# Second experts of a decoder kernel: the norm's scale and shift applied by Gelu behind the transposition, weights in six groups

## The chip, the core and the metric

One core of a Trainium2 chip runs the whole kernel as one program. The metric is device time in microseconds. TensorE is called PE in the profile, its weight loads PEld, VectorE DVE, ScalarE ACT, GpSimd POOL and SyncE SP; a q behind a name is that engine's instruction queue, as where it issues a DMA.

## The reference

A decoder with two layers works on x of shape (16, 100, 256). Each layer has attention, cross attention and a mixture of experts, each followed by a layer norm. The last mixture is the part that changes. Each of the 1600 rows goes to 2 of 16 experts:

```python
h = jnp.einsum('nc,ech->neh', x_flat, W1) + b1
h = _layernorm(h, g1, be1)      # (h - mean) * rsqrt(var + eps) * g1 + be1
h = jax.nn.gelu(h, approximate=False)
expert_out = jnp.einsum('neh,eho->neo', h, W2) + b2
```

The two chosen results are weighted, summed, added to x and normalised. Both W are 256 by 256 for each expert, g1 and be1 are 256 long, all float32.

## The kernel before

`gelu_experts` (L2281) is the last stage but one; `combine` follows. Earlier stages have sorted the rows by expert into `xs`, padded so that each of the 40 tiles of 128 rows belongs to one expert. `routes.row` and `routes.expert` tell for each tile where it begins and which expert it has; engines read them into registers.

The stage is a software pipeline that every engine walks by itself through `tiles` (L2321). In step i, TensorE transposes x of tile i+2 (L2383), multiplies tile i+1 by W1 and adds b1 through a two-row product (L2391, L2392), transposes the activated tile i-1 (L2397) and multiplies tile i-2 by W2, with b2 (L2404, L2405). VectorE takes the sums of tile i+1 (`bn_stats`, L2451), its mean and variance, and for tile i subtracts and scales (`hn`, L2455), multiplies by g1 (`hg`, L2463) and adds be1 (`hb`, L2471). GpSimd computes 1/sqrt (L2364). ScalarE copies the transposed x out of PSUM (L2415), copies the transposed activations of tile i-1 out (`hT`, L2419), applies Gelu to tile i (`ha`, L2423) and copies y of tile i-2 out (L2428). Steps run from -2 (from -4 on SyncE) to 41, in a loop of four steps per turn from step 6 on. Waits are on semaphores through `need`.

All weights are fetched once, into SBUF. ScalarE issues these DMAs before anything else, in five groups of experts (0, 1, 2 to 3, 4 to 7, 8 to 15), for each w1, the copies of g1 and be1 on all 128 partitions (`gb`), and w2 (L2429 to L2432). SyncE issues the identity and the biases, then in each step the load of x of tile i+4 (L2341) and the store of y of tile i-2 (L2347). Between them, in steps -1 to 2, stand the calls of `release` (L2331), which waits for a group and raises `w_ready` once per expert; TensorE waits for `w_ready` of its tile's expert. In step 2 SyncE releases groups 3 and 4.

VectorE also computes the tables for `combine`: the weights in step 2, the result rows in step 4 (L2443 to L2446). ScalarE computes their exponentials behind its DMA issues.

Of the kernel before, what the change touches and what calls it, by code (L numbers as in the profile page):

```python
# [22 lines left out]
F32 = mybir.dt.float32  # L23
# [2257 lines left out]
def gelu_experts(nc, dram, routes, bd, xs, ys):  # L2281
# [11 lines left out]
    gb = st.sb("gb", [P, 2, E1, F1])  # L2293
    b1, b2 = (st.sb(n, [2, E1, F1], F32R) for n in ("b1", "b2"))
    GROUPS = ((0, 1), (1, 2), (2, 4), (4, 8), (8, 16))
# [11 lines left out]
    hn = st.sb("hn", [P, F1])  # L2307
    hg = st.sb("hg", [P, F1])
    hb = [st.sb(f"hb{k}", [P, F1]) for k in both]
    ha = [st.sb(f"ha{k}", [P, F1]) for k in both]  # L2310
# [7 lines left out]
    s = {n: st.sem(n) for n in ("w_in", "b_in", "w_ready", "half", "xT_ps", "xT_sb", "h_ps", "stat", "mv", "ve", "rstd", "hn", "hg", "hb", "ha", "hT_ps", "hT_sb", "y_ps", "y_sb")}  # L2318
# [5 lines left out]
    with st.block() as block:  # L2324
        @block.sync
        def _(sp):
            sp.dma_start(ident[:, :], dram["ident"]).then_inc(s["w_in"], 16)
            for n, t in enumerate((b1, b2)):
                sp.dma_start(t[:, :, :].bitcast(F32), bd[n]).then_inc(s["b_in"], 16)

            def release(g):  # L2331
                sp.wait_ge(landed_group[g], 48)
                for e in range(*GROUPS[g]):
                    sp.sem_inc(s["w_ready"], 1)

            def body(at):
                i = at.i
                if at.on(4):
                    row = sp.value_load(routes.row[0:1, bass.ds(i + 4, 1)], min_val=0, max_val=SPARE)
                    need(sp, s["xT_ps"], i + 1)  # L2340
                    sp.dma_start(x[at.slot(4)][:, :], xs[bass.ds(row, P), :]).then_inc(x_landed[at.slot(4)], 16)  # L2341
                if isinstance(i, int) and i in (-1, 0, 1, 2):
                    for g in {-1: (0,), 0: (1,), 1: (2,), 2: (3, 4)}[i]:
                        release(g)
                if at.on(-2):
                    need(sp, s["y_sb"], i - 1)
                    sp.dma_start(ys[i - 2], y[at.slot(-2)][:, :]).then_inc(stored[at.slot(-2)], 16)  # L2347
            tiles(sp, body, 4)
            for k in ring:
                sp.wait_ge(stored[k], 16 * (T // 4))  # L2350
# [17 lines left out]
        def _(pe):  # L2368
# [4 lines left out]
            def body(at):  # L2373
# [19 lines left out]
                if at.on(-1):  # L2393
                    need(pe, s["ha"], i)
                    need(pe, s["hT_sb"], i - 1)
                    for c in range(KC):
                        done = pe.transpose(ps_t[:, c * P:(c + 1) * P], ha[at.slot(-1, 2)][:, c * P:(c + 1) * P], ident[:, :])  # L2397
                    done.then_inc(s["hT_ps"], 1)
# [10 lines left out]
        def _(act):  # L2409
            def body(at):  # L2410
                i = at.i
                if at.on(2):
                    need(act, s["xT_ps"], i + 3)
                    need(act, s["h_ps"], i + 1)
                    act.activation(xT[at.slot(2, 2)][:, :, :], ps_x[:, 0:D].rearrange("p (c n) -> p c n", c=KC), ACT.Copy).then_inc(s["xT_sb"], 1)  # L2415
                if at.on(-1):
                    need(act, s["hT_ps"], i)
                    need(act, s["y_ps"], i - 3)
                    act.activation(hT[at.slot(-1, 2)][:, :, :], ps_t[:, 0:F1].rearrange("p (c n) -> p c n", c=KC), ACT.Copy).then_inc(s["hT_sb"], 1)  # L2419
                if at.on(0):  # L2420
                    need(act, s["hb"], i + 1)
                    need(act, s["hT_ps"], i - 1)
                    act.activation(ha[at.slot(0, 2)][:, :], hb[at.slot(0, 2)][:, :], ACT.Gelu).then_inc(s["ha"], 1)  # L2423
# [5 lines left out]
            for g, (e0, e1) in enumerate(GROUPS):  # L2429
                act.dma_start(w1[:, e0:e1, :, :], dram["ff1_w1"][:, e0:e1]).then_inc(landed_group[g], 16)  # L2430
                act.dma_start(gb[:, :, e0:e1, :], dram["ff1_gb"][:, :, e0:e1]).then_inc(landed_group[g], 16)
                act.dma_start(w2[:, e0:e1, :, :], dram["ff1_w2"][:, e0:e1]).then_inc(landed_group[g], 16)  # L2432
            tables.exponentials(act)
# [3 lines left out]
        def _(dve):  # L2437
            tables.differences(dve)

            def body(at):  # L2440
# [11 lines left out]
                if at.on(0):  # L2452
                    need(dve, s["rstd"], i + 1)
                    need(dve, s["hg"], i)
                    dve.tensor_scalar(hn[:, :], ps_h[at.slot(0, 2)][:, 0:F1], mv[at.slot(0, 2)][:, 0:1], rstd[at.slot(0, 2)][:, 0:1], ALU.subtract, ALU.mult).then_inc(s["hn"], 1)  # L2455
# [4 lines left out]
                if at.on(0):  # L2460
                    need(dve, s["hn"], i + 1)
                    need(dve, s["hb"], i)
                    dve.tensor_tensor(hg[:, :], hn[:, :], gb[:, 0, expert, :], ALU.mult).then_inc(s["hg"], 1)  # L2463
# [4 lines left out]
                if at.on(0):  # L2468
                    need(dve, s["hg"], i + 1)
                    need(dve, s["ha"], i - 1)  # L2470
                    dve.tensor_tensor(hb[at.slot(0, 2)][:, :], hg[:, :], gb[:, 1, expert, :], ALU.add).then_inc(s["hb"], 1)  # L2471
# [114 lines left out]
def layout(inputs):  # L2586
# [65 lines left out]
    t["ff1_gb"] = np.broadcast_to(np.stack([a["L1_ffn_g1"], a["L1_ffn_be1"]])[None], (P, 2, E1, F1))  # L2652
# [14 lines left out]
```

## Time and profile before

| what | value |
|---|---|
| median of 3 runs | 1585.46 us (1585.33 to 1586.87) |
| the profiled execution, its own time | 1589.83 us |
| its span in the trace | 1588.2 us |
| TensorE busy over the span | 1312.2 us (83%) |
| VectorE, ScalarE, GpSimd busy | 967.5, 608.0, 830.1 us |
| DMA, mean over the span | 120 GB/s |
| mean granted clock of TensorE | 0.909 |

All rows come from the one profiled execution, and times in them count from the start of its span. The share of busy time is a mean over stages with different limits; what matters for this change is the stretch of the stage, from about 1353 to 1525 us. The granted clock is a share of 2.4 GHz: 1.00 is 2.4 GHz and 0.50 is 1.2 GHz.

### The profile page before, as it was taken

The page shows a single profiled execution, that of the slowest core. Times are in us where ns is not written, and L with a number is a line of the kernel's source. Part 1 is how long each engine was busy: PE and PEld are TensorE (multiplying, and loading weights), DVE is VectorE, ACT ScalarE, POOL GpSimd, SP SyncE. Part 2 cuts the span into 40 slices and gives each one's busy share as a digit, 9 for nine tenths or more (in the row PEclk, how much of TensorE's full clock was granted, in tenths as well). Part 3 has the DMA queues.
Part 4 walks back from the last instruction along what each step waited for, and adds up shares of the span by engine and source line. Part 5 has one row for each costly group of instructions (what it writes and reads, how often), then busy time and mean ns, then how long its engine had stood idle before and what let it go on. Part 6 is the DMA issues. An engine that isn't in the chain of part 4 may idle for free. (4 is left out here: it accounts for less than half of the span.)

```text
span 1588.2 us, 37438 instructions
## 1 busy us (share of the span) xinstructions
PE 1312.2 (83%) x11474; PEld 1110.4 (70%) x11475; DVE 967.5 (61%) x3120; ACT 608.0 (38%) x1397; POOL 830.1 (52%) x860
## 2 busy tenths in 40 slices
PE   7999969999988289999999588699989994589920
PEld 6888848888877168787888587589888893356610
DVE  2777745777766554333444388567879884345536
ACT  1444425555444122222222298254444441134310
POOL 1522447777754346666650378576767743112256
PEclk7999989999998589999999799899999996689965
DMA  3100156666672531242100232576666642822223
GB/s 110 39 23 18 31 151 185 178 182 178 168 205 62 199 148 36 106 157 108 36 26 24 81 103 68 145 206 185 184 168 177 170 103 82 343 72 76 76 83 103
DMA packets 123559, 190.31 MB, mean 120 GB/s; under 512 B 36718, under 2 KB 108062, under 8 KB 120862
## 3 DMA queue, kind: packets, MB, share of 16 engines
q1 hardware_dynamic: 102306, 105.55, 23.3%
q10 hardware_dynamic: 11632, 46.74, 10.4%
q0 software_dynamic: 9488, 36.35, 6.7%
q8 instruction: 71, 1.16, 0.3%
q14 instruction: 62, 0.51, 0.1%
HBM read 133.88 MB, written 57.80 MB: 121 GB/s over the span
## 5 line engine op out<-in xcount | busy, mean ns | idle before, releaser
L1261 ACT ACTIVATE xa_m_pT<-xa_m_ps_t 121x400 f32<-121x400 f32 (+1 forms) x384 | 180.7, 504 | 196.5 <-PE xa_m_ps_t L1142 192.1
L1142 PE MATMUL xa_m_ps_t<-xa_qs,xa_ks 112*121 112x200 f32 (+1 forms) x768 | 158.1, 312 | 11.1 <-POOL xa_qs L1070 9.1
L1123 PE MATMUL xa_m_ps_s<-xa_ks,xa_qs 96*100 96x362 f32 x512 | 137.2, 350 | 33.6 <-PEq L155 21.2
L1070 POOL TENSOR_TENSOR xa_qs<-xa_m_nzT,xa_w_pick 16x800 fp32r<-16x800 f32 x64 | 98.7, 1543 | 103.5 <-ACT xa_m_nzT L1249 67.8
L1142 PEld LDWEIGHTS xa_m_ps_t<-xa_qs,xa_ks 112*121 112x121 f32 (+1 forms) x768 | 129.9, 191 | 23.3 <-issue 7.9
L1303 DVE TENSOR_REDUCE xa_m_nmx<-xa_m_ps_s 100x2 f32<-100x722 f32 x128 | 115.0, 905 | 49.3 <-PE xa_m_ps_s L1123 47.7
L1311 DVE CUSTOM_DVE_ANT_0 xa_m_junk<-xa_m_ps_s,xa_mb 100x361 bf16<-100x361 f32 x256 | 125.4, 530 | 11.8 <-issue 11.7
L1885 DVE TENSOR_TENSOR ff_h<-ff_ps_u,ff_rg 128x512 f32<-128x512 f32 x64 | 44.3, 692 | 119.9 <-PE ff_ps_u L1803 77.5
L1833 PE MATMUL ff_ps_y<-w_split,ff_hT_hi 128*128 x256 | 99.3, 420 | 7.0 <-DVE ff_hT_lo L1889 5.2
L1108 POOL DMA_INDIRECT xs<-xa_m_xo,r_slot x64 | 65.8, 1028 | 74.1 <-DVE r_slot L1406 64.3
L2364 POOL TENSOR_TENSOR ff_rstd<-ff_ve,ff_minus_half 128x1 f32<-128x1 f32 x40 | 30.6, 766 | 130.7 <-DVE ff_ve L2467 130.7
L1123 PEld LDWEIGHTS xa_m_ps_s<-xa_ks,xa_qs 96*100 96x100 f32 x512 | 73.5, 171 | 36.1 <-issue 34.7
L1858 ACT ACTIVATE ff_hT_hi<-ff_ps_h 128x512 fp32r<-128x512 f32 x64 | 38.4, 599 | 145.4 <-PE ff_ps_h L1812 145.4
L1803 PE MATMUL ff_ps_g<-w_split,ff_xT_hi 128*128 x256 | 85.4, 415 | 5.1 <-POOL w_split L1705 3.9
L1803 PE MATMUL ff_ps_u<-w_split,ff_xT_hi 128*128 x256 | 82.8, 405 | 0.0
L1853 ACT ACTIVATE ff_rg<-ff_ps_g 128x512 f32<-128x512 f32 x64 | 38.3, 598 | 103.5 <-PE ff_ps_g L1803 103.5
L1210 PE MATMUL xa_m_ps_o<-xa_m_pT,xa_va 121*32 121x100 f32 (+1 forms) x3072 | 75.7, 255 | 0.4 <-DVE xa_m_y L1339 0.3
L345 POOL TENSOR_TENSOR sa_rot<-sa_pc,sa_psn 128x300 f32<-128x300 f32 x16 | 13.1, 822 | 113.4 <-DVE sa_psn L613 113.4
L1834 PE MATMUL ff_ps_y<-w_split,ff_hT_lo 128*128 x256 | 72.4, 283 | 0.0
L1140 PE MATMUL xa_m_ps_t<-xa_m_mbT,xa_m_maskid 121*121 121x400 bf16 (+1 forms) x192 | 66.9, 348 | 5.4 <-POOL xa_qs L1070 3.6
L1210 PEld LDWEIGHTS xa_m_ps_o<-xa_m_pT,xa_va 121*32 121x32 f32 (+1 forms) x3072 | 68.6, 112 | 3.7 <-issue 0.7
L1833 PEld LDWEIGHTS ff_ps_y<-w_split,ff_hT_hi 128*128 128x128 f32 x256 | 48.6, 190 | 25.5 <-issue 16.9
(336 smaller groups left out, 3832.6 us busy)
## 6 DMA issues: line engine op xcount, KB each, us to landing
xa_ks<-kd ACTq DMA_DIRECT2D x180, 181.0 KB, 3.6
kd<-xa_kp SPq DMA_DIRECT2D x64, 362.0 KB, 3.6
w_raw<-in_ff_w POOLq DMA_DIRECT2D x4, 3072.0 KB, 10.7
xa_ctx<-in_ctxT SPq DMA_DIRECT2D x32, 361.0 KB, 4.5
xa_qs<-qd SPq DMA_DIRECT2D x192, 50.0 KB, 2.1
ff_x<-xs SPq DMA_DIRECT2D x72, 128.0 KB, 2.0
w_first<-in_ff_w POOLq DMA_DIRECT2D x3, 3072.0 KB, 10.4
ys<-ff_y SPq DMA_DIRECT2D x72, 128.0 KB, 1.7
```

The costliest lines, as they stand in the source:

```text
L1070: pool.tensor_tensor(qs[k][rows, h, :, :, :].rearrange("p r g n -> p (r g) n"), nzT[h][rows, :].unsqueeze(1).to_broadcast([ONES, 8, ROWS]) ...
L1108: pool.indirect_dma_start(xs, bass.IndirectOffsetOnAxis(ap=routes.slot[:, k, i - 3:i - 2], axis=0), xo[at.slot(-3)][:, :], None).then_inc( ...
L1123: done = pe.matmul(ps_s[0:ROWS, 2 * (p % 2) + r, 0:KEYS_EVEN], qs[at.slot(1)][0:PACK, p // 4, r, p % 4, :], ks[k][0:PACK, p, :], start=Tru ...
L1140: pe.matmul(bank, maskid[0:kn, 0:kn], mbT[k][0:kn, c, :].unsqueeze(1).to_broadcast([kn, 4, ROWS]), start=True, stop=False)
L1142: done = pe.matmul(ps_t[0:kn, u % 2, g * 2 * ROWS:(g + 1) * 2 * ROWS], ks[k][0:PACK + ONES, 2 * t + g, k0:k0 + kn], qs[at.slot(0)][0:PACK ...
L1210: done = pe.matmul(ps_o[g * VW:(g + 1) * VW, j * ROWS:(j + 1) * ROWS], va[prv][0:kn, k, h, :], pT[prv][0:kn, h, k, :], start=k == 0, stop= ...
L1261: act.activation(pT[at.slot(0, 2)][0:kn, 4 * t:4 * t + 4, c, :], ps_t[0:kn, u % 2, 0:QUAD].rearrange("p (h n) -> p h n", h=4), ACT.Exp).th ...
L1303: dve.tensor_reduce(nmx[k][:, 2 * p:2 * p + 2], ps_s[0:ROWS, 2 * (p % 2):2 * (p % 2) + 2, 0:KEYS], AX.X, ALU.max, negate=True).then_inc(s[ ...
L1311: done = dve.tensor_tensor_reduce(junk[:, 2 * (p % 2) + r, :], ps_s[0:ROWS, 2 * (p % 2) + r, 0:KEYS], mb[k][:, :], -1.0, -2.0 * MASKED, AL ...
L1803: done = pe.matmul(bank[:, :], xT[nx][par][:, c, :], gu[:, at, nw, m, c, k * HALF:(k + 1) * HALF], start=c == 0 and nx == nw, stop=c == KC ...
L1833: pe.matmul(ps_y[:, :].rearrange("p (n d) -> p n d", n=2), hT[0][:, q, :], down[:, at_post, :, q, :], start=q == 0, stop=False)
L1834: done = pe.matmul(ps_y[:, 0:D], hT[1][:, q, :], down[:, at_post, 0, q, :], start=False, stop=q == FC - 1)
```

## The change

The norm's scale and shift are no longer applied by VectorE. The tile `hn` is transposed as it is; behind the transposition the 256 channels lie on partitions, so g1 and be1 are one number per partition and half tile, and ScalarE's Gelu takes them as its scale and bias while it copies out of PSUM. This takes two Gelus of 128 columns. `hg`, `hb`, `ha` and the Gelu on `hb` go. The host stores g1 and be1 as columns, `[128, 16, 2, 2]`, in place of copies `[128, 2, 16, 256]`. VectorE copies the columns of the tile's expert into a small tile `gbs`, so that ScalarE reads a fixed address.

The weights come in six groups: the last, experts 8 to 15, is split in two. Groups 0 to 2 are issued by ScalarE ahead of its first work, group 3 in its step -2 and groups 4 and 5 in step -1. The identity and the biases move from SyncE's queue to ScalarE's. SyncE releases groups 2 to 5 in step 1, none in step 2.

```diff
-    gb = st.sb("gb", [P, 2, E1, F1])
+    gb = st.sb("gb", [P, E1, 2, KC])
+    gbs = [st.sb(f"gbs{k}", [P, 1, 2, KC]) for k in both]
-    GROUPS = ((0, 1), (1, 2), (2, 4), (4, 8), (8, 16))
+    GROUPS = ((0, 1), (1, 2), (2, 4), (4, 8), (8, 12), (12, 16))
...
-            sp.dma_start(ident[:, :], dram["ident"]).then_inc(s["w_in"], 16)
-            for n, t in enumerate((b1, b2)):
-                sp.dma_start(t[:, :, :].bitcast(F32), bd[n]).then_inc(s["b_in"], 16)
...
-                if isinstance(i, int) and i in (-1, 0, 1, 2):
-                    for g in {-1: (0,), 0: (1,), 1: (2,), 2: (3, 4)}[i]:
+                if isinstance(i, int) and i in (-1, 0, 1):
+                    for g in {-1: (0,), 0: (1,), 1: range(2, len(GROUPS))}[i]:
                         release(g)
...
-                    need(pe, s["ha"], i)
+                    need(pe, s["hn"], i)
                     need(pe, s["hT_sb"], i - 1)
                     for c in range(KC):
-                        done = pe.transpose(ps_t[:, c * P:(c + 1) * P], ha[at.slot(-1, 2)][:, c * P:(c + 1) * P], ident[:, :])
+                        done = pe.transpose(ps_t[:, c * P:(c + 1) * P], hn[at.slot(-1, 2)][:, c * P:(c + 1) * P], ident[:, :])
...
+                if isinstance(i, int) and i in (-2, -1):
+                    for g in {-2: (3,), -1: (4, 5)}[i]:
+                        fetch(g)
                 if at.on(-1):
                     need(act, s["hT_ps"], i)
                     need(act, s["y_ps"], i - 3)
-                    act.activation(hT[at.slot(-1, 2)][:, :, :], ps_t[:, 0:F1].rearrange("p (c n) -> p c n", c=KC), ACT.Copy).then_inc(s["hT_sb"], 1)
-                if at.on(0):
-                    need(act, s["hb"], i + 1)
-                    need(act, s["hT_ps"], i - 1)
-                    act.activation(ha[at.slot(0, 2)][:, :], hb[at.slot(0, 2)][:, :], ACT.Gelu).then_inc(s["ha"], 1)
+                    need(act, s["gbs"], i)
+                    for c in range(KC):
+                        g, b = (gbs[at.slot(-1, 2)][:, 0, n, c:c + 1] for n in both)
+                        done = act.activation(hT[at.slot(-1, 2)][:, c, :], ps_t[:, c * P:(c + 1) * P], ACT.Gelu, scale=g, bias=b)
+                    done.then_inc(s["hT_sb"], 1)
...
-            for g, (e0, e1) in enumerate(GROUPS):
+            def fetch(g):
+                e0, e1 = GROUPS[g]
                 act.dma_start(w1[:, e0:e1, :, :], dram["ff1_w1"][:, e0:e1]).then_inc(landed_group[g], 16)
-                act.dma_start(gb[:, :, e0:e1, :], dram["ff1_gb"][:, :, e0:e1]).then_inc(landed_group[g], 16)
+                if g == 0:
+                    for n, t in enumerate((b1, b2)):
+                        act.dma_start(t[:, :, :].bitcast(F32), bd[n]).then_inc(s["b_in"], 16)
+                    act.dma_start(gb[:, :, :, :], dram["ff1_gb"]).then_inc(s["gb_in"], 16)
                 act.dma_start(w2[:, e0:e1, :, :], dram["ff1_w2"][:, e0:e1]).then_inc(landed_group[g], 16)
+
+            act.dma_start(ident[:, :], dram["ident"]).then_inc(s["w_in"], 16)
+            for g in (0, 1, 2):
+                fetch(g)
...
-                    need(dve, s["hg"], i)
-                    dve.tensor_scalar(hn[:, :], ps_h[at.slot(0, 2)][:, 0:F1], mv[at.slot(0, 2)][:, 0:1], rstd[at.slot(0, 2)][:, 0:1], ALU.subtract, ALU.mult).then_inc(s["hn"], 1)
+                    need(dve, s["hT_ps"], i - 1)
+                    dve.tensor_scalar(hn[at.slot(0, 2)][:, :], ps_h[at.slot(0, 2)][:, 0:F1], mv[at.slot(0, 2)][:, 0:1], rstd[at.slot(0, 2)][:, 0:1], ALU.subtract, ALU.mult).then_inc(s["hn"], 1)
...
-                    need(dve, s["hn"], i + 1)
-                    need(dve, s["hb"], i)
-                    dve.tensor_tensor(hg[:, :], hn[:, :], gb[:, 0, expert, :], ALU.mult).then_inc(s["hg"], 1)
+                    if isinstance(i, int) and i == 0:
+                        dve.wait_ge(s["gb_in"], 16)
+                    need(dve, s["hT_sb"], i - 1)
+                    dve.tensor_copy(gbs[at.slot(0, 2)][:, :, :, :], gb[:, bass.ds(expert, 1), :, :]).then_inc(s["gbs"], 1)
...
-                if at.on(0):
-                    need(dve, s["hg"], i + 1)
-                    need(dve, s["ha"], i - 1)
-                    dve.tensor_tensor(hb[at.slot(0, 2)][:, :], hg[:, :], gb[:, 1, expert, :], ALU.add).then_inc(s["hb"], 1)
```

## Rows read from the trace of the kernel before

**Rows 1.** Waits, stage's stretch: engine line, awaited: us, times, longest.
```profile
SPq L2334 <- DMA ff_w<-in_ff_w: 26.3, 5, 14.7
...
PEld ff_ps_x L2383 <- DMA ff_x<-xs: 8.7, 1, 8.7
```

**Rows 2.** Busy time per stretch; last: granted clock, DMA share, GB/s.
```profile
1360.68:1380.03 19.35, 16.04 (x40) 9.37 (x40) 7.93 (x34) 4.99 (x12) 2.45 (x4) 0.50 1.03 412
...
1395.14:1405.69 10.55, 10.55 (x29) 6.78 (x29) 3.62 (x14) 2.34 (x6) 1.09 (x2) 0.55 0.21 62
1405.69:1512.45 106.76, 101.26 (x441) 65.40 (x441) 58.98 (x218) 42.54 (x126) 24.00 (x32) 1.00 0.24 74
...
1360.00:1362.00 2.00, 0.66 (x2) 0.29 (x2) 0.00 (x0) 0.00 (x0) 0.00 (x0) 0.50 1.03 355
```

**Rows 3.** SyncE's signals of the last group (L2334), durations, first to last start.
```profile
L2334 SPq EVENT_SEMAPHORE  x1: 17/17/17, 1390.9 to 1390.9; - x1
...
L2334 SPq EVENT_SEMAPHORE  x7: 17/17/17, 1391.0 to 1391.8; - x7
```

**Rows 4.** Timeline, head of the stage: start, us, engine, line, operation.
```profile
1352.99 0.37 ACTq L2430 DMA_DIRECT2D ff_w<-in_ff_w  x1
...
1363.48 0.36 ACT L2415 ACTIVATE ff_xT<-ff_ps_x 128x256 f32<-128x256 f32 x1
...
1364.45 2.00 PE L2391 MATMUL ff_ps_h<-ff_w,ff_xT 128*128 x4
...
1380.03 0.69 PE L2383 MATMUL ff_ps_x<-ff_ident,ff_x 128*128 128x128 f32 x2
...
1383.98 0.17 DVE L1618 TENSOR_SCALAR ff_tb_gap<-r_ntf 100x15 f32<-100x15 f32 x1
...
1387.97 0.17 DVE L1625 CAST r_slot<-ff_tb_sm 100x16 int32<-100x16 f32 x1
...
1392.98 0.34 SPq L2341 DMA_DIRECT2D ff_x<-xs  x1
...
1395.14 0.69 PE L2383 MATMUL ff_ps_x<-ff_ident,ff_x 128*128 128x128 f32 x2 [8.50 <-DMA ff_x<-xs]
...
1405.69 0.44 PE L2383 MATMUL ff_ps_x<-ff_ident,ff_x 128*128 128x128 f32 x2
```

**Rows 5.** ScalarE's DMA queue, 1352 to 1395: packets, MB, share.
```profile
q10 hardware_dynamic: 2800, 12.58, 74.1%
```

**Rows 6.** ScalarE's and VectorE's groups: count, busy us, mean ns, idle before.
```profile
L2423 ACT ACTIVATE ff_ha<-ff_hb 128x256 f32<-128x256 f32 x40 | 16.7, 416 | 56.3 <-DVE ff_hb L2471 56.3
...
L2419 ACT ACTIVATE ff_hT<-ff_ps_t 128x256 f32<-128x256 f32 x40 | 15.4, 384 | 34.5 <-PE ff_ps_t L2397 34.5
...
L2160 ACT ACTIVATE rec_decay<-rec_delta,rec_minus_a 128x100 f32<-128x100 f32 x32 | 10.3, 376 | 0.9 <-DVE rec_delta L2264 0.9
...
L2423 ACT ACT_TABLE_LOAD x1 | 1.3, 1283 | 0.0
...
L2463 DVE TENSOR_TENSOR ff_hg<-ff_hn,ff_gb 128x256 f32<-128x256 f32 x40 | 17.0, 425 | 2.1 <-issue 0.4
```

**Rows 7.** Busy time per stretch around two gaps of TensorE; clock third from last.
```profile
466.00:467.00 1.00, 0.07 (x1) 0.10 (x1) 0.00 (x0) 0.00 (x0) 0.44 (x1) 0.52 0.98 252
...
472.00:473.00 1.00, 1.00 (x36) 1.00 (x32) 0.01 (x1) 0.00 (x0) 0.00 (x0) 0.56 0.96 353
...
1391.00:1392.00 1.00, 0.00 (x0) 0.00 (x0) 0.00 (x0) 0.56 (x2) 0.24 (x1) 0.53 0.00 0
```

**Rows 8.** Timeline of TensorE, first work behind a gap in an earlier stage.
```profile
466.93 0.90 PE L1123 MATMUL xa_m_ps_s<-xa_ks,xa_qs 96*100 96x362 f32 x2 [5.21 <-issue]
```

**Rows 9.** Timeline of TensorE at the end of the stage.
```profile
1515.01 0.44 PE L2397 MATMUL ff_ps_t<-ff_ident,ff_ha 128*128 128x128 f32 x2 [1.01 <-ACT ff_ha L2423]
...
1517.12 0.51 PE L2397 MATMUL ff_ps_t<-ff_ident,ff_ha 128*128 128x128 f32 x2 [0.48 <-ACT ff_ha L2423]
...
1521.34 0.38 PE L2405 MATMUL ff_ps_y<-ff_b,ff_ones_r 2*128 x1
```

More of the change, by code:

```diff
@@ L2306, in gelu_experts @@
     tick = st.sb("tick", [P, 1])
[L2307 to L2310, printed above, removed]
+    hn = [st.sb(f"hn{k}", [P, F1]) for k in both]
     hT = [st.sb(f"hT{k}", [P, KC, P]) for k in both]
@@ L2317, in gelu_experts @@
     landed_group = [st.sem(f"w_landed{g}") for g in range(len(GROUPS))]
-    s = {n: st.sem(n) for n in ("w_in", "b_in", "w_ready", "half", "xT_ps", "xT_sb", "h_ps", "stat", "mv", "ve", "rstd", "hn", "hg", "hb", "ha", "hT_ps", "hT_sb", "y_ps", "y_sb")}
+    s = {n: st.sem(n) for n in ("w_in", "b_in", "gb_in", "w_ready", "half", "xT_ps", "xT_sb", "h_ps", "stat", "mv", "ve", "rstd", "hn", "gbs", "hT_ps", "hT_sb", "y_ps", "y_sb")}
     x_landed, stored = ([st.sem(f"{n}{k}") for k in ring] for n in ("x_landed", "stored"))
@@ L2326, in _ @@
         def _(sp):
-            sp.dma_start(ident[:, :], dram["ident"]).then_inc(s["w_in"], 16)
-            for n, t in enumerate((b1, b2)):
-                sp.dma_start(t[:, :, :].bitcast(F32), bd[n]).then_inc(s["b_in"], 16)
             def release(g):
-                sp.wait_ge(landed_group[g], 48)
+                sp.wait_ge(landed_group[g], 32)
                 for e in range(*GROUPS[g]):
@@ L2651, in layout @@
         t[f"ff1_b{n}"] = a[f"L1_ffn_b{n}"][None]
-    t["ff1_gb"] = np.broadcast_to(np.stack([a["L1_ffn_g1"], a["L1_ffn_be1"]])[None], (P, 2, E1, F1))
+    t["ff1_gb"] = np.stack([a["L1_ffn_g1"], a["L1_ffn_be1"]], axis=1).reshape(E1, 2, KC, P).transpose(3, 0, 1, 2)
     return {k: np.ascontiguousarray(v) for k, v in t.items()}
```

## The prediction

> **What bounds the kernel now.** The change touches only the second expert stage, 1353 to 1525 us of the profile, so I read that stretch. First the table of waits: TensorE is held by a transfer once after it has started, 8.7 us for rows of x, and SyncE stood 26.3 us in all for weights, 14.7 us of that for the last group [rows 1]. Then the stretches. From 1405.69 to 1512.45 TensorE is busy 101.26 of 106.76 us at the full clock, while VectorE has 58.98 and ScalarE 42.54 us of work [rows 2]: TensorE's own order sets the pace, 32 steps at 3.34 us each. The waits of ScalarE and VectorE there cost nothing. What is lost is lost at the head. Before 1380 TensorE works at half clock (1.2 GHz) beside full DMA engines, 412 GB/s, and the steps after the stall begin at half clock again [rows 2].
>
> Why is x late? SyncE issues both the loads of x and the signals that weights have landed, in one order. In step 2 it waits for the last groups; the first of the last eight signals is at 1390.9, the last at 1391.8 [rows 3]. Only then come the store of y 0 and the load of x 7, issued at 1392.98. TensorE, which needs x 7 to open step 5, goes on at 1395.14, 2.16 us after that issue, and opens step 7 at 1405.69 [rows 4]. So the head is bound by the last byte of weights. The granted clock in steps 5 and 6 makes it worse: two steps take 10.55 us where 6.7 are the rule.
>
> **Bytes.** The copies of scale and shift (P x 2 x 16 x 256 floats) are 4.19 MB of the 12.58 MB that ScalarE's queue moves [rows 5]; the new tensor has 0.03 MB. The last group, 8 experts, is 6.29 MB and SyncE waited 14.7 us for it [rows 1], 0.428 MB per us. So 4.16 MB less is 9.7 us. In step 1 instead of 2 SyncE goes into the wait with one load of x less ahead of it, 0.13 MB, 0.3 us. Landing moves from 1390.9 to 1380.9. The last group sends four signals, not eight, so 0.4 us instead of 0.9: SyncE is free at 1381.3.
>
> **The new queue positions.** All remaining groups are now waited for in step 1, so x 6, not x 7, is behind the wait, and with it the stores of y; TensorE waits for x 6 in step 4. SyncE needs the row's register, about 0.7 us, then issues: 1382.0. With 2.16 us to use [rows 4], step 4 opens at 1384.1.
>
> **Where TensorE is by then.** SyncE loses three issues ahead of x 0 (identity and two biases), 1 us. ScalarE has 10 issues ahead of its first work, not 15; its last issue ended 10.0 us after the first, so ten take about 6.5 us [rows 4]; with the exponentials behind them the first xT is ready near 1360.3, not 1363.84. The first product then starts at 1360.3 to 1361, not 1364.45; I take 1360.3. Group 3 (2 issues) lies ahead of xT 1 and groups 4 and 5 (4 issues) ahead of xT 2: 1.3 and 2.7 us, under the first two products, 2.6 us each at half clock with the transposes between; without that cover they would push the start back by as much, still inside the wait that follows. From first product to step 3 took 15.6 us [rows 4]: now 1375.9. Step 3 takes 3.5 us if the clock has risen, 5.7 if not. TensorE is ready for x 6 at 1379.4 to 1381.6 and stands 2.5 to 4.7 us. The earlier start itself is worth nothing; the wait for x 6 swallows it.
>
> VectorE's result tables, 1383.98 to 1388.14, lay under the stall of before [rows 4]. Now they come in step 4, after step 3's vectors, near 1379.5 to 1383.7, again under the stall and the first half-clock product. Without that cover the product of tile 6, which needs hn 4, would wait about 2.6 us.
>
> **The clock.** It fell inside waits about as long as this one. In a gap of 5.21 us of another stage it stood at 0.52 in the last microsecond and rose only after 472.0, over 5 us into the work that began at 466.93; in the stall of this stage, which began at 1386.64, it fell right after 1391, 4.4 us in [rows 7, 8]. I therefore take a fall: step 4 runs at half clock, 5.67 us as step 5 did, then two steps at 3.34: step 7 opens at 1384.1 + 5.7 + 6.7 = 1396.5. Against 1405.69 that is **-9.2 us**. Bounds: -7.7 if the low clock lasts 9.5 us as in this stage (5.7 + 4.9 + 3.3), -11.6 if it never falls.
>
> **The steady part.** TensorE's instructions are the same in number, form and order; hn takes the place of ha. Two vector operations of 0.425 us [rows 6] leave VectorE and one copy of four columns comes, near 0.17 us as the last small cast of the tables [rows 4]. ScalarE loses a 256-column Gelu (0.416) and a copy (0.384), and gets two Gelus of 128 columns with both operands per partition. The nearest row is Exp on 100 columns with one such operand, 0.376 [rows 6]; 0.38 and 0.60 are my bounds, 0.45 my value, the pair 0.9 us. ScalarE keeps about 1.65 us per 3.34 us step. The next transposition may overwrite ps_t only when the pair is done, and has 2.6 us. Cost nothing, cover 1.7 us; I keep 0 to +0.5 us in all. The Trainium skill (ScalarE: Activation LUTs, What ACT_TABLE_LOAD costs) speaks against a lighter ScalarE: each per-partition operand adds about 93 ns and each instruction has a fixed part. By that page the pair is 0.84 us, slightly more than the 0.80 us removed; the sum stays.
>
> **The end.** At the end TensorE has no products of tile h to hide behind: it waited 1.01 us and 0.48 us for Gelu before the last transpositions, its clock fell, and the last product ended at 1521.72 [rows 9]. Now transposition 38 need not wait, 39 waits for hn 39 (ready near 1515.3), then y 38 and y 39 follow, 1.6 us each: end near 1518.5, 3.2 us sooner; with the clock falling anyway 2 us. I take **-2.7 us**.
>
> **Sum.** -9.2 - 2.7 = -11.9 us. The profiled execution took 1589.83 us (span 1588.2), so 1577.9 there. The median of the runs is 1585.46, 4.4 us below that execution; the difference is carried over whole: **1573.6 us**.
>
> **The rivals.**
> 1. The weights flow more slowly. They now come in more and smaller pieces, and the stretch with small pieces moved only 355 GB/s [rows 2]. At that rate the last 6.3 MB take 17.7 us, not 14.7: landing 3 us later, -8.9 in all, 1576.6. For it: issues are also split by ScalarE's work. Against: pieces of 0.5 to 1 MB are not that small, and the whole stretch from 1360.68 held 412 GB/s with such pieces in it [rows 2]. The Trainium skill (DMA: Bandwidth & Descriptors, Measured) has 341 GB/s for 1 MB and 425 for 16 MB; by it 6.3 MB would take 18.4 us, 0.7 us more. Chance 0.16.
> 2. The clock holds or the wait is short: -14.3, 1571.2. For it the gap may be only 2.5 us; against it both falls [rows 7]. Chance 0.15.
> 3. The change gives nothing at the head: landing stays at 1390.9, because what paces it is not bytes. Then x 6 comes at 1394.0, three steps cost 13.9 us, +2.2 and the end's -2.7: 1585.0. Against: 0.428 MB per us is the rate of the whole full stretch. Chance 0.06.
> 4. Slower: ScalarE becomes the bound. If the table of Gelu has to be loaded again after each Copy, two loads of 1.283 us a tile [rows 6] make 1.65 + 2.57 = 4.2 us a step against 3.34, +30 us over 35 steps, 1604. It decides from 3.7 us a step on. Against: Copy and Gelu alternate over 40 tiles now with a single load [rows 6]. Chance 0.03.
>
> My forecast has 0.58, and 0.02 are left for something else.
>
> **Numbers.** A change of 0.2%, 3.2 us, is about what this kernel's measurement can tell from none. Faster: 0.58 + 0.16 + 0.15 and 0.01 of the rest, 0.90; within: 0.06; slower: 0.03 and 0.01 of the rest, 0.04. The range holds the forecast with its bounds (-7.7 and -11.6 at the head, -2 and -3.2 at the end: 1570.7 to 1575.8), and rivals 1 and 2 with a margin of some 2.5 us for a landing earlier or later: 1568.5 to 1579.
>
> **What would show it.** Last signal of weights near 1381; one wait of TensorE for x in step 4, 2.5 to 5 us, then half clock for one to two steps; step 7 near 1396.5; from there to the last product of h 106 to 107 us, as before; ScalarE's pair near 0.9 us and one table load for Gelu; last y some 12 us sooner. Wrong it is if the last signal comes after 1386, if steps take other than 3.34 us, or if a wait for hn stands in step 5.

## The result, and the profile of the changed kernel

The changed kernel takes 1564.29 us (median of 4 runs, 1559.61 to 1567.37) beside 1585.39 us for the kernel before on the same chip (4 runs, 1582.93 to 1586.87). The ratio is 0.9871, with a 95% interval of 0.9848 to 0.9894. That is 21.1 us less. The forecast was 11.9 us less, and 1564.29 lies below its range. The profiled execution took 1562.95 us (span 1561.3).

The second expert stage begins at slightly different places in different executions: the POOL instruction that opens it stands at 1352.98 us in the trace of before and at 1348.81 in that of after. So I compare times from the start of the stage:

| from the stage's start, us | before | after | forecast for after |
|---|---|---|---|
| last signal that weights have landed | 38.8 | 28.6 | 28.3 |
| TensorE's wait for x is over | 42.2 (step 5) | 31.8 (step 4) | 31.1 (step 4) |
| step 7 opens | 52.7 | 43.0 | 43.5 |
| last product of h, and so the 32 steps between | 159.5, 106.8 | 140.3, 97.3 | 106.8 between |
| last product of y, and so the end part | 168.7, 9.3 | 146.3, 6.0 | 6.6 for the end part |
| first operation of the next stage | 172.2 | 149.8 | |

The stage is 22.4 us shorter: 9.7 at the head, 9.4 in the steady part, 3.3 at the end. The head and the end came as forecast. The steady part is the surprise: there 106.8 us were forecast to stay as they were.

The waits of after, 1355 to 1510 us (engine, line, awaited: us, times, longest), answer to [rows 1]:

```profile
PEld ff_ps_x L2379 <- DMA ff_x<-xs: 9.2, 1, 9.2
...
SPq L2328 <- DMA ff_w<-in_ff_w: 21.1, 6, 5.6
```

There is still one long wait for x, and SyncE still stands for weights, with no single wait over 5.6 us. The stretches of after (length; busy time and count of PE, PEld, DVE, ACT, POOL; granted clock, DMA share, GB/s) answer to [rows 2]:

```profile
1354.92:1371.70 16.78, 14.93 (x53) 9.14 (x53) 7.41 (x41) 6.27 (x14) 2.49 (x5) 0.82 1.00 397
1371.70:1380.65 8.95, 0.00 (x0) 0.00 (x1) 3.40 (x11) 0.38 (x1) 0.28 (x1) 0.66 0.53 201
1380.65:1391.80 11.15, 11.15 (x42) 7.43 (x42) 3.50 (x18) 4.33 (x11) 1.20 (x3) 0.82 0.26 72
1391.80:1489.12 97.32, 97.32 (x441) 65.12 (x440) 36.16 (x186) 48.90 (x125) 17.48 (x32) 1.00 0.26 82
1489.12:1495.14 6.02, 6.02 (x27) 3.90 (x26) 1.79 (x8) 3.55 (x9) 0.55 (x1) 1.00 0.20 66
```

In the fourth row TensorE is never idle: 97.32 us busy of 97.32. In [rows 2] it had the same 441 instructions at the same full clock, but 101.26 busy us in 106.76. Over the 32 steps that is 3.04 us a step, not 3.34. (From one transposition of x to the next it is 3.09 us in every step of after, and 3.40 on average in before; the last of the 32 steps transposes no x and is shorter.) ScalarE has more work than before (48.90 against 42.54) and VectorE less (36.16 against 58.98). The last row is the end: the clock holds and nothing waits. The timeline of after answers to [rows 4] and [rows 9]:

```profile
1378.47 0.35 SPq L2335 DMA_DIRECT2D ff_x<-xs  x1
...
1380.65 0.69 PE L2379 MATMUL ff_ps_x<-ff_ident,ff_x 128*128 128x128 f32 x2 [8.96 <-DMA ff_x<-xs]
...
1391.81 0.44 PE L2379 MATMUL ff_ps_x<-ff_ident,ff_x 128*128 128x128 f32 x2
...
1492.15 0.44 PE L2393 MATMUL ff_ps_t<-ff_ident,ff_hn 128*128 128x128 f32 x2
```

From the issue of x 6 to TensorE it is 2.18 us; in before it was 2.16. SyncE's signals of the last group in after answer to [rows 3]:

```profile
L2328 SPq EVENT_SEMAPHORE  x4: 17/17/17, 1377.2 to 1377.4; - x4
```

ScalarE's DMA queue in after, 1345 to 1385 us (packets, MB, share), answers to [rows 5], and ScalarE's new groups to [rows 6]:

```profile
q10 hardware_dynamic: 2024, 8.55, 55.1%
```
```profile
L2421 ACT ACTIVATE ff_hT<-ff_ps_t,ff_gbs 128x128 f32<-128x128 f32 x80 | 32.3, 453 | 46.7 <-PE ff_ps_t L2393 46.7
L2421 ACT ACT_TABLE_LOAD x1 | 1.3, 1283 | 0.4 <-DVE ff_gbs L2471 0.4
```

8.55 MB instead of 12.58, one table load, and 32.3 us of ScalarE for 40 tiles: the pair of Gelus costs 0.81 us, a little less than my 0.9.

**Where the steady part's gain comes from.** I had read [rows 2] as TensorE pacing itself. It left 5.5 us idle there, and these rows of before, from the table of waits over 1405 to 1512 us, say where (us, times, longest):

```profile
PEld ff_ps_x L2383 <- issue: 8.1, 15, 0.8
PE ff_ps_x L2383 <- issue: 5.2, 14, 0.7
```

The two rows are the same gaps, seen once on the weight loads and once on the products: fourteen times the array was idle ahead of the transposition of x, 5.2 of the 5.5 us, and awaited nothing that the profile shows: "issue". After has no such row. The timeline of two neighbouring steps of before shows a step without and a step with the gap:

```profile
1439.83 0.42 ACT L2423 ACTIVATE ff_ha<-ff_hb 128x256 f32<-128x256 f32 x1 [1.29 <-DVE ff_hb L2471]
1440.77 0.20 PEld L2397 LDWEIGHTS ff_ps_t<-ff_ident,ff_ha 128*128 128x128 f32 x2
1442.90 0.20 PEld L2383 LDWEIGHTS ff_ps_x<-ff_ident,ff_x 128*128 128x128 f32 x2 [0.71 <-issue]
1442.93 0.42 ACT L2423 ACTIVATE ff_ha<-ff_hb 128x256 f32<-128x256 f32 x1 [1.29 <-DVE ff_hb L2471]
1444.73 0.20 PEld L2397 LDWEIGHTS ff_ps_t<-ff_ident,ff_ha 128*128 128x128 f32 x2
1446.28 0.20 PEld L2383 LDWEIGHTS ff_ps_x<-ff_ident,ff_x 128*128 128x128 f32 x2
```

In the first step the Gelu ends at 1440.25 and its transposition starts 0.52 us later, and the next transposition of x has a gap of 0.71. In the second the Gelu ends 1.38 us ahead of its transposition (1443.35 to 1444.73), and there is no gap. What stands between is on TensorE's sequencer: rows PEldq, where the semaphore waits, branches and register loads of its program stand, while the products run on the array (rows PE). Its own instructions between the Gelu and the transposition of x are these: the end of a wait (L64 is the helper `need`), the branch of the loop (L110), and the two register loads of the experts at the head of a step, each with an assertion on the loaded value:

```profile
L64 PEldq EVENT_SEMAPHORE  x1: 51/51/51, 1440.3 to 1440.3; - x1
...
L110 PEldq COMPARE_BRANCH  x1: 208/208/208, 1440.9 to 1440.9; - x1
...
L2376 PEldq TENSOR_LOAD <-r_expert x1: 344/344/344, 1441.3 to 1441.3; - x1
...
L2378 PEldq TENSOR_LOAD <-r_expert x1: 304/304/304, 1442.1 to 1442.1; - x1
...
L2378 PEldq SEQ_ASSERT  x1: 18/18/18, 1442.6 to 1442.6; - x1
```

The wait ends at 1440.3, with the Gelu (1440.25). From the first load to the last assertion is 1.3 us, and 0.3 us later the transposition starts: it could not start sooner. The step without a gap has that assertion at 1445.7, 0.6 us ahead of its transposition at 1446.28. In after it is at 1434.2, 0.9 us ahead:

```profile
L2374 PEldq SEQ_ASSERT  x1: 18/18/18, 1434.2 to 1434.2; - x1
...
1435.10 0.20 PEld L2379 LDWEIGHTS ff_ps_x<-ff_ident,ff_x 128*128 128x128 f32 x2
```

So **theory A**, as the expectations below call it: in before the sequencer stood at its wait for `ha`, and only after it could it run on to the next step's loads. The array had queued work and was busy, so the wait cost nothing where it stood; its price came a moment later, when the loads lay open. In after the transposition awaits `hn`, which the product with W1 of the same step has already awaited (it is done 2.1 us ahead of its transposition, 1434.55 to 1436.65), so the wait holds nothing and the sequencer stays ahead. The rivals: VectorE's heavy work in the same stretch (**theory D**), and the weights' new order.

The whole stretch of before fits theory A, with one addition. Ahead of each of the fourteen gaps, of 0.17 to 0.65 us, the Gelu ended 0.32 to 0.72 us before its transposition; leads of 0.84 us and more left no gap, and one lead of 0.52 left none either. The size of a gap does not follow from the lead alone: the seven gaps of 0.44 us and more all stand in the first step of a turn of the loop, every fourth step, where the sequencer also has the loop's branch. From the end of the wait to the first load it took 1.0 us there (1440.3 to 1441.3) and 0.6 us at the small gap two steps later (1447.5 to 1448.1). After has the branch too (1435.8), and no gap.

The gaps hold all of the gain, not only the 5.5 us that show as idle. The products behind a gap start later after the transposition of x, and take longer, than in a step without one:

```profile
1439.22 0.44 PE L2383 MATMUL ff_ps_x<-ff_ident,ff_x 128*128 128x128 f32 x2
1439.50 1.03 PE L2391 MATMUL ff_ps_h<-ff_w,ff_xT 128*128 x4
...
1442.91 0.43 PE L2383 MATMUL ff_ps_x<-ff_ident,ff_x 128*128 128x128 f32 x2 [0.52 <-issue]
1443.37 1.12 PE L2391 MATMUL ff_ps_h<-ff_w,ff_xT 128*128 x4
```

A turn of four steps takes 13.66 us on average in before and 12.37 in after. Of these 1.3 us some 0.75 show as idle; the rest stands as busy right at the gaps, where neighbouring instructions no longer overlap.

### The profile page after: what moved, and what is told of

Its sections match the earlier page's. It is cut to its first block and busy times, and to the rows that moved or that the text cites. A ratio compares the mean times of both kernels' runs of the same rounds, so it can differ in the third digit from the quotient of the medians.

```text
span 1561.3 us, 37267 instructions
## 1 busy us (share of the span) xinstructions
PE 1292.6 (83%) x11474; PEld 1099.0 (70%) x11475; DVE 937.4 (60%) x3080; ACT 615.3 (39%) x1397; POOL 822.4 (53%) x860
## 3 DMA queue, kind: packets, MB, share of 16 engines
q10 hardware_dynamic: 10856, 42.71, 10.1%
## 5 line engine op out<-in xcount | busy, mean ns | idle before, releaser
L2360 POOL TENSOR_TENSOR ff_rstd<-ff_ve,ff_minus_half 128x1 f32<-128x1 f32 x40 | 22.0, 550 | 119.6 <-DVE ff_ve L2475 119.6
L2458 DVE BATCH_NORM_STATS2 ff_stat<-ff_ps_h 128x6 f32<-128x256 f32 x40 | 17.3, 432 | 88.6 <-PE ff_ps_h L2388 88.2
```

## The experiments

**One half of the change alone: the norm.** The changed kernel with before's five groups, its queue positions and its steps of release.

```diff
...
-    GROUPS = ((0, 1), (1, 2), (2, 4), (4, 8), (8, 12), (12, 16))
+    GROUPS = ((0, 1), (1, 2), (2, 4), (4, 8), (8, 16))
...
-                    for g in {-1: (0,), 0: (1,), 1: range(2, len(GROUPS))}[i]:
+                    for g in {-1: (0,), 0: (1,), 1: (2,), 2: (3, 4)}[i]:
...
-            for g in (0, 1, 2):
+            for g in range(5):
                 fetch(g)
...
```

> The kernel after, with the five groups, the queue positions and the steps of release of the kernel before; only the norm's part of the change is in. Theory A (late Gelu held TensorE's sequencer): the 32 steps from step 7 to the last product of tile h take 97 to 98 us, as after, not 106.8, and no idle time stands before the transpositions of x. Rival B (the shorter steps come from the new order of weights): 106 to 107 us. Head: the bytes are gone here too, so the last signal of weights comes 28.5 to 29.5 us behind the stage's start (before 38.8, after 28.6), and TensorE waits for x 7 in step 5, not x 6 in step 4; step 7 opens about 40 us behind the start (before 52.7, after 43.0). In all 22 to 26 us faster than before by A, 13 to 16 by B.

1565.68 us (4 runs), ratio 0.9888 (0.9837 to 0.9939). The last signal comes 30.2 us into the stage (28.5 to 29.5 expected), step 7 opens at 43.7 (about 40 expected), and the stretch with the 32 steps is, in the columns of [rows 2]:

```profile
1391.52:1488.85 97.33, 97.33 (x441) 65.11 (x441) 36.16 (x186) 48.90 (x125) 17.44 (x32) 1.00 0.26 82
```

All three gains are in this half: 9.0 us at the head, 9.4 in the steps, 3.3 at the end. The bytes set the landing; their order moves it by 1.6 us at most. By the medians this half alone is 18.9 us faster than before; 22 to 26 were expected. The price of VectorE's result tables without their cover shows here too, in the head of this kernel's timeline:

```profile
1383.94 1.78 PE L2391 MATMUL ff_ps_h<-ff_w,ff_xT 128*128 x4 [2.11 <-DVE ff_hn L2460]
```

**The other half alone: the weights.** Before's norm and copies, with six groups, the new positions and the new steps of release.

```diff
...
-                    for g in {-1: (0,), 0: (1,), 1: (2,), 2: (3, 4)}[i]:
+                    for g in {-1: (0,), 0: (1,), 1: range(2, len(GROUPS))}[i]:
...
+                if isinstance(i, int) and i in (-2, -1):
+                    for g in {-2: (3,), -1: (4, 5)}[i]:
+                        fetch(g)
...
```

> The kernel before with the six groups, queue positions and steps of release of the kernel after; scale and shift still come as copies, 4.19 MB more, and VectorE applies them. Theory A: steps from 7 on stay at 106 to 107 us for 32. By the byte count the last signal is still 38 to 39 us behind the start, TensorE waits for x 6 in step 4 and opens step 7 52 to 54 us behind the start: no gain or up to 2 us lost, in all within 3 us of before. If queue positions are worth something by themselves (rival), the head is 5 us or more shorter.

1587.84 us (10 runs), ratio 1.0021 (0.9999 to 1.0043): no change that the interval tells from none, and 3.3 us worse by the medians. The last signal is at 39.2, as in before, but step 7 opens at 57.2, later than in before (52.7) and than the 52 to 54 expected. The 32 steps have their gaps (first row), and ScalarE's timeline shows what the new positions cost while four megabytes more are queued:

```profile
1406.11:1513.33 107.22, 101.32 (x441) 65.39 (x441) 59.36 (x220) 42.59 (x126) 24.26 (x32) 1.00 0.23 74
```
```profile
1360.82 3.25 ACTq L2434 DMA_DIRECT2D ff_gb<-in_ff_gb  x1
1364.11 2.83 ACTq L2435 DMA_DIRECT2D ff_w<-in_ff_w  x1
1367.04 0.38 ACT L2411 ACTIVATE ff_xT<-ff_ps_x 128x256 f32<-128x256 f32 x1 [8.69 <-issue]
```

Two issues took 3.25 and 2.83 us instead of 0.37 [rows 4], and ScalarE's copy of xT behind them was late; TensorE waited 4.8 us for it. The Trainium skill (DMA: Bandwidth & Descriptors, Issuing engines are not separate DMA queues) says that issuing from several engines saves only issue time, which is usually small relative to the DMA itself; these two rows are an exception, as 1.05 MB take about 2.5 us at the 412 GB/s of [rows 2] (an estimate).

**Theory A on the kernel before.** One register load moved from the head of the step to behind the product of h; nothing else.

```diff
-                if at.on(-2):
-                    past = pe.value_load(routes.expert[0:1, bass.ds(i - 2, 1)], min_val=0, max_val=E1 - 1)
...
                     pe.matmul(ps_h[at.slot(1, 2)][:, 0:F1], ones_r[:, :], b1[:, expert, :], start=False, stop=True).then_inc(s["h_ps"], 1)
+                if at.on(-2):
+                    past = pe.value_load(routes.expert[0:1, bass.ds(i - 2, 1)], min_val=0, max_val=E1 - 1)
```

> The kernel before with one edit on TensorE: the register load of the expert of tile i-2 stands behind the product of tile i+1, ahead of the wait for Gelu, not at the head of the step. Theory A: the gaps of 0.4 to 0.85 us before the transpositions of x are two register loads of some 0.6 us each that TensorE's sequencer can begin only after Gelu's signal has let it past; with one of them moved ahead of that wait the gaps go or shrink to under 0.2 us, and the 32 steps take 98 to 101 us, not 106.8: 6 to 9 us faster in all. Rival C (the load on VectorE and ScalarE, or something in memory, slows the steps): no change.

1574.97 us (10 runs), ratio 0.995 (0.9924 to 0.9976), and the 32 steps:

```profile
1400.83:1499.23 98.40, 98.40 (x441) 65.29 (x441) 59.34 (x220) 42.46 (x126) 24.53 (x32) 1.00 0.25 81
```

The idle gaps are gone and 8.4 us of the 9.4 are back, with VectorE's and ScalarE's work untouched. The Gelu still ends only 0.31 to 0.73 us ahead of its transposition, as late as ahead of the gaps of before; what changed is that one load less lies behind it.

**Theory A from the other side.** The changed kernel, in which TensorE again awaits ScalarE: a Copy of hn into ha, and the transposition reads ha. First early, behind the hT of the same step.

```diff
...
-                    need(pe, s["hn"], i)
+                    need(pe, s["ha"], i)
...
+                if at.on(0):
+                    need(act, s["hn"], i + 1)
+                    need(act, s["hT_ps"], i - 1)
+                    act.activation(ha[at.slot(0, 2)][:, :], hn[at.slot(0, 2)][:, :], ACT.Copy).then_inc(s["ha"], 1)
...
```

> The kernel after with a ScalarE copy of hn, 256 columns, in the place where Gelu stood before, and TensorE transposes that copy; the two Gelus behind the transposition stay. VectorE's two operations stay out. Theory A: what counts is how late the awaited signal comes. The copy ends about 1 us earlier in the step than Gelu did before, as hg and hb are missing, so a part of the gaps comes back: 32 steps take 98 to 103 us, not 97.3, where steps have a gap the signal is under 0.6 us ahead of the transposition. Rival D (the two VectorE operations themselves cost the time): 97 to 98 us. ScalarE gets 2.0 us of work per 3.1 us step.

1566.21 us (4 runs), ratio 0.9889 (0.9851 to 0.9926); 32 steps in 97.34 us. The expected partial return of the gaps did not come. Its timeline gives the reason:

```profile
1430.04 0.41 ACT L2427 ACTIVATE ff_ha<-ff_hn 128x256 f32<-128x256 f32 x1
1431.96 0.44 PE L2394 MATMUL ff_ps_t<-ff_ident,ff_ha 128*128 128x128 f32 x2
```

The copy ends 1.5 us ahead of the transposition (1.37 at the least over the steps read). That is above the 0.84 us from which on leads left no gap in before. So it isn't the awaited engine that matters, but how late its signal is. The next kernel makes it late.

**The same copy, late.** It stands now behind the xT of the following step; otherwise the same.

```diff
...
+                if at.on(-1):
+                    need(act, s["hn"], i)
+                    need(act, s["hT_ps"], i - 2)
+                    act.activation(ha[at.slot(-1, 2)][:, :], hn[at.slot(-1, 2)][:, :], ACT.Copy).then_inc(s["ha"], 1)
```

> The kernel of e4 (after, with a ScalarE copy of hn that TensorE transposes) with the copy one place later in ScalarE's order: behind the copy of x of the next step, so that it ends about 0.2 to 0.5 us ahead of the transposition that awaits it, as Gelu did before in its late steps (0.3 to 0.5 us). The same operations as e4, and VectorE's two operations stay out. Theory A (the late signal holds TensorE's sequencer, whose register loads then lie open): gaps of 0.3 to 0.7 us stand before the transpositions of x in most steps, 32 steps take 104 to 118 us. Theory D (the work of VectorE's two operations): 97 to 98 us, as e4.

One run, 1576.75 us. The 32 steps, one step of the timeline, and the sequencer's last instruction ahead of x:

```profile
1392.21:1501.28 109.07, 103.77 (x440) 65.91 (x441) 36.17 (x186) 58.55 (x157) 17.03 (x32) 1.00 0.24 74
```
```profile
1441.45 0.41 ACT L2419 ACTIVATE ff_ha<-ff_hn 128x256 f32<-128x256 f32 x1
1442.34 0.20 PEld L2394 LDWEIGHTS ff_ps_t<-ff_ident,ff_ha 128*128 128x128 f32 x2
1444.51 0.20 PEld L2380 LDWEIGHTS ff_ps_x<-ff_ident,ff_x 128*128 128x128 f32 x2 [0.75 <-issue]
```
```profile
L2375 PEldq SEQ_ASSERT  x1: 18/18/18, 1444.2 to 1444.2; - x1
```

The copy ends 0.48 us ahead of its transposition (0.43 to 0.56 over the steps read), and the gap of before is back, 0.75 us, right behind the assertion at 1444.2. The steps take 109.07 us, more than before's 106.76, with VectorE's light load. With the same instructions in the same number as the kernel above, the later copy alone makes 11.7 us. The step shown is again the first of a turn of the loop.

**VectorE's work excluded.** The kernel before with its two vector operations kept, whose results nothing uses: the Gelu reads hn, so scale and shift are left out of the result. `hn` gets two buffers, as in the changed kernel, and VectorE's `hn` awaits `ha` and `hg` of a step earlier (not shown).

```diff
-    hn = st.sb("hn", [P, F1])
+    hn = [st.sb(f"hn{k}", [P, F1]) for k in both]
...
-                    need(act, s["hb"], i + 1)
+                    need(act, s["hn"], i + 1)
                     need(act, s["hT_ps"], i - 1)
-                    act.activation(ha[at.slot(0, 2)][:, :], hb[at.slot(0, 2)][:, :], ACT.Gelu).then_inc(s["ha"], 1)
+                    act.activation(ha[at.slot(0, 2)][:, :], hn[at.slot(0, 2)][:, :], ACT.Gelu).then_inc(s["ha"], 1)
...
```

> The kernel before, but Gelu reads hn; VectorE still computes hg and hb, whose result nobody reads, so scale and shift of the norm are left out of the result. VectorE has all its work, ScalarE too; only the chain to Gelu is two operations shorter. Theory A: Gelu's signal is about 1 us ahead of the transposition in every step, no gaps, 32 steps in 97 to 99 us. Theory D: 106 to 107 us as before. The head stays as before: last signal near 39 us behind the start.

```profile
1409.17:1506.51 97.34, 97.34 (x441) 65.13 (x441) 59.19 (x220) 48.70 (x125) 25.26 (x32) 1.00 0.26 82
```

VectorE is busy 59.19 us, as in before, and the 32 steps take 97.34: theory D falls. The Gelu now ends 1.57 to 1.66 us ahead of its transposition. The stage is 13.5 us shorter than before's, 9.4 of that in these steps. The one time, 1581.20 us, says less than the stage: in this execution the stage began at 1357.83, 4.9 us later than in before, with the same code ahead of it.

**What is left at the head.** After's 8.95 us wait is for x 6, whose load stands in SyncE's queue behind all signals of weights. The releases are spread so that no load of x that is needed soon is behind them.

```diff
-                if isinstance(i, int) and i in (-1, 0, 1):
-                    for g in {-1: (0,), 0: (1,), 1: range(2, len(GROUPS))}[i]:
+                if isinstance(i, int) and i in (-1, 0, 1, 2, 4, 5):
+                    for g in {-1: (0,), 0: (1,), 1: (2,), 2: (3,), 4: (4,), 5: (5,)}[i]:
```

> The kernel after with the groups released one by one: group 2 in SyncE's step 1, 3 in step 2, 4 in step 4, 5 in step 5. Theory H (TensorE's 9.0 us wait is SyncE's position in its queue, not the DMA engines): loads of x 6 to x 8 go out ahead of the last waits, the wait for x is under 2 us; but VectorE's result tables in step 4 have lost their cover and the product of tile 6 waits 2 to 3 us for hn 4, as in e1 (2.1 us). Step 7 opens 33 to 37 us behind the start, not 43.0: 5 to 9 us faster than after. Rival (the loads of x are late because the DMA engines are full): the wait for x stays at 5 us or more.

1555.91 us (4 runs), ratio 0.9825 (0.9797 to 0.9853). Step 7 opens 39.8 us into the stage, not 43.0; 33 to 37 were expected. The wait for x is down to this row, and the clock still fell, after TensorE had stood from 1373.4 to 1375.2; the expected wait for hn 4 was 0.2 us, not 2 to 3:

```profile
PEld ff_ps_x L2379 <- DMA ff_x<-xs: 2.9, 2, 2.0
```
```profile
1374.00:1375.00 1.00, 0.00 (x0) 0.00 (x0) 0.32 (x2) 0.00 (x0) 0.00 (x0) 1.00 0.34 120
1375.00:1376.00 1.00, 0.55 (x3) 0.32 (x3) 0.92 (x6) 0.31 (x1) 0.00 (x0) 0.86 0.17 56
1376.00:1377.00 1.00, 1.00 (x3) 0.82 (x4) 0.00 (x0) 0.07 (x1) 0.55 (x1) 0.50 0.47 124
```

**The same, with VectorE's result tables at the end of the stage.**

```diff
-                if isinstance(i, int) and i == 4:
+                if isinstance(i, int) and i == T:
                     tables.result_rows(dve)
```

> The kernel of e6 with VectorE's result tables moved from step 4 to step 40, behind the last norm, where only the last two products with W2 are left. The wait for hn 4 goes, and with it any fall of the clock: step 7 opens 30 to 33 us behind the start; the tables end with the stage and cost 0 to 1 us there. In all 9 to 13 us faster than after, near 1553 us.

1558.71 us (5 runs), ratio 0.9837 (0.9817 to 0.9856). In the profiled execution the head is 36.3 us (30 to 33 expected) and TensorE waits 0.2 us for x, 3.5 us better than the kernel above, but the medians do not show it, and they are not near the 1553 us expected. I therefore ran this kernel again beside the changed kernel on one chip, and beside the changed kernel with the tables alone moved.

> The kernel after, unchanged, beside the next one on the same chip: about 1565 us. In the stage: last signal near 28.6 us, step 7 near 43 us behind the start, 32 steps in 97.3 us. Over executions the moment at which TensorE's clock rises in the head may differ, by which TensorE comes sooner or later to its wait for x 6; the end of that wait should not move by over 1 us, if the landing of the weights sets it.

> The kernel of e7 again (groups released one by one, result tables at the end), for its time beside the kernel after on one chip: the stage 6 to 9 us shorter than after's, the total 4 to 9 us below after's median.

> The kernel after with only VectorE's result tables moved from step 4 to step 40. Their cover in step 4 is the wait for x 6, so nothing is won at the head: step 7 still opens near 43 us behind the start; at the end 0 to 1 us lost. If the tables did cost time in the kernel after, step 7 would open 2 us or more earlier.

The changed kernel: 1560.87 us (6 runs, 1558.70 to 1565.43), ratio to before 0.9867 (0.9842 to 0.9892). Releases spread and tables moved: 1555.98 us (6 runs, 1548.45 to 1558.66), ratio 0.9824 (0.9796 to 0.9852). Tables alone moved: 1561.50 us, one run. The waits for x in these three, in that order:

```profile
PEld ff_ps_x L2379 <- DMA ff_x<-xs: 5.6, 2, 4.7
```
```profile
PEld ff_ps_x L2379 <- DMA ff_x<-xs: 0.9, 1, 0.9
```
```profile
PEld ff_ps_x L2379 <- DMA ff_x<-xs: 7.4, 2, 6.5
```

Spread releases and moved tables together are worth 4.9 us beside the changed kernel (each of the six runs is below each of its six), and 4.5 us of that are seen in the stage (150.2 to 145.7). In the stage I had expected 6 to 9. Step 7 opens at 38.9 in this execution, at 36.3 in the earlier one of the same kernel, at 43.4 in the changed kernel and 45.0 with the tables alone moved. So moving the tables brings nothing while the stall covers them (step 7 even opened 1.6 us later, in one execution), and whether it is worth anything once the stall is gone stays open. Both kernels with spread releases beat both kernels of the study, the one before by 25 to 28 us, and the changed one by about 5 us where the two ran on one chip.

## Why the prediction was wrong, point by point

**The step that failed** is the term "The steady part", put as "Cost nothing, cover 1.7 us; I keep 0 to +0.5 us in all". It measured -9.4 us (106.76 to 97.32), far outside that bound, and with it the time came out below the range. The instructions of TensorE were the same in number, form and order, as I wrote; that does not mean that their pace is their own. I took 3.34 us a step for TensorE's pace because no wait for data stood there, and did not ask what the 5.5 idle us of that row were. The bound excluded a gain for no reason, and none of the rivals had one there. My own sign of being wrong, steps that take other than 3.34 us, came. In its place the runs show: the wait for `ha` is replaced by one for `hn`, which is already met when the sequencer comes to it, and the register loads and the loop's branch go under the array's work. Moving one load in the kernel before brings 8.4 us; a late signal in the changed kernel loses 11.7. With the missing term the forecast would have been 1573.6 - 9.4 = 1564.2.

**Bytes and landing: right.** Forecast 28.3 us into the stage for the last signal, measured 28.6; 38.8 with the copies. The norm alone gives it (30.2), the order of the weights alone does not (39.2).

**The new queue positions: right.** x 6 in step 4, issued at 29.7 (29.0 forecast), wait over at 31.8 (31.1).

**Where TensorE is by then: wrong, without effect on the sum.** I expected it at the wait 2.5 to 4.7 us ahead of its end; it stood there 8.95 us. The first product came as forecast, 7.8 us into the stage (7.3 forecast), but from there to step 3 it took 11.6 us, not 15.6. The clock was at full speed from 1361 us, 12 us into the stage, where I had carried over the half clock that before kept until 1380, 27 us into its stage:

```profile
1360.00:1361.00 1.00, 1.00 (x4) 0.57 (x2) 0.00 (x0) 0.10 (x1) 0.57 (x1) 0.57 1.02 423
1361.00:1362.00 1.00, 0.87 (x4) 0.39 (x3) 0.47 (x2) 0.10 (x1) 0.00 (x0) 1.00 1.00 416
```

VectorE's table operations ran under that stall, as forecast (the first at 1371.28, the last at 1375.27). In the second profiled execution of the changed kernel the clock rose only at 1370.5 and the wait was 4.5 us, inside my bounds; it ended 31.2 us into the stage, against 31.8 in the first. That bears out the step's own sentence, that an earlier start is worth nothing.

**The clock: right.** It fell inside the wait, from 1.00 to 0.50 between 1374 and 1376, and rose again between 1384 and 1385. Three steps took 11.15 us; I had 12.4. The head came to -9.7 for -9.2: step 4 opened 0.7 us later than forecast and the three steps were 1.2 us shorter, which in part cancel.

**The end: near, but in part by luck.** -3.3 us for -2.7, with bounds of -2 and -3.2. The clock did not fall there (1.00 over the last stretch). But the two kernels that keep before's Gelu there, with the weights' half alone and with the moved load, have the same waits of 1.01 and 0.48 us and yet the clock at 1.00, and took 7.7 us for this part, not 9.3. So 1.6 of the 3.3 us are a fall of the clock in the one execution of before that I had read; the missing waits give 1.7.

**The Gelu pair: right side, small error.** 0.81 us for 0.9, a table load once. The estimate that I had set beside it was mis-added: by the Trainium skill (ScalarE: Activation LUTs, What ACT_TABLE_LOAD costs) an activation takes 186 ns and 0.833 ns a column, 93 ns more for each per-partition operand, and neighbours overlap by 93 ns. From these figures the pair is estimated at 0.86 us, not 0.84; 0.81 was measured.

**The rivals.** Landing 3 us later (1): measured 0.3 later. The clock holds (2): it fell. Nothing at the head (3): -9.7. ScalarE the bound (4): 48.90 us of work in 97.32. Against (3) I had called 0.428 MB per us the rate of the whole full stretch; [rows 2] has 412 GB/s there, 0.412, which would make the saving 10.1 us, not 9.7.

**What stays open.** Of the 9.4 us 5.5 are idle time of TensorE in the rows of before; the other 3.9 stand in them as busy (101.26 against 97.32, for the same instructions), at the same gaps. The ends of matmuls are modelled, so the effect of the whole is measured, its split into idle and busy isn't. It is not known why the clock rises at 1361.0 in one execution and at 1370.5 in another of the same kernel.

## What to carry to other kernels

A wait that costs the array nothing still holds its sequencer: when a busy engine shows small gaps called "issue", look at what its sequencer must do next (register loads, the branch of a loop) and at how long before its use the last awaited signal came, then await something older or move the load behind a long product. Before a step time is called an engine's own pace, account for its idle part row by row. A load whose place in a queue is behind signals for something slow inherits their time: find the position, and put releases where nothing urgent follows.

## What the runs showed of the hardware

- In the 32 steps of before, a signal of ScalarE 0.84 us or more ahead of its use left no gap; with 0.32 to 0.72 us there were gaps of 0.17 to 0.65, except once. The large ones stand where the loop's branch is (0.21 us, 0.4 with its register operations). Two register loads with their operations took 1.3 us of TensorE's sequencer in the step shown, 0.30 and 0.34 of it for the loads themselves.
- The length of the wait never shows: no view of before has TensorE waiting for `ha` between 1405 and 1512 us, and of the wait that ended with the Gelu at 1440.3 there is an instruction of 51 ns. The Trainium skill (Perfetto Trace Analysis, Sequencer-only Instruction (DRAIN, etc)) says that the profiler records only the execution of such an instruction, not its wait; the trace agrees, with 51 ns shown there, and a price of 9.4 us over the 32 steps.
- In the kernel with the weights' half alone, where the copies of scale and shift are still queued, two DMA issues on ScalarE's queue took 3.25 and 2.83 us, where the first of the stage in before took 0.37, and the copy of xT behind them had to wait.
- The start of the stage itself moved between 1345 and 1358 us in executions with the same code ahead of it. One profiled execution can't size a few us of a stage unless both are measured from the stage's own start.
